# GpSimd's residual addition: 512 columns in each instruction instead of 256

### What does this kernel compute?

```python
def _L0_conv_ref(x, w1, gamma1, beta1, mean1, var1, w2, gamma2, beta2, mean2, var2):
    out = _pad(x)
    out = _conv(bsign(out), bsign(w1))
    out = jax.nn.relu(_bn(out, gamma1, beta1, mean1, var1))
    out = _pad(out)
    out = _conv(bsign(out), bsign(w2))
    out = _bn(out, gamma2, beta2, mean2, var2) + x
    return jax.nn.relu(out)
...
x = x + _L0_conv_ref(_gn(x), ...)
```

### What was edited?

The constant `ADDS` is the number of instructions in which GpSimd adds a whole image; it becomes 2. Each instruction of `add_input` then works on 512 columns. An image takes 2 instructions instead of 4, and a tail image, of which GpSimd adds the first half, 1 instead of 2. The counts that others wait for (`added`) follow from the same constant; waits and the order of instructions stay.

```diff
         FOLD = 5
         SCAL = 9
-        ADDS = 4
+        ADDS = 2
         HALVES = 2
```

### Where does the old version spend its time?

The page is one execution under the profiler, slowest core; times in us unless marked ns, Lnnn a source line. Parts: engine busy times, 40 slices in busy tenths (PEclk is TensorE's granted clock), DMA queues, the critical chain, the costliest instruction groups (busy, mean ns, idle before and its releaser), DMA issues.

```text
span 164.6 us, 2363 instructions
## 1 busy us (share of the span) xinstructions
PE 143.4 (87%) x625; PEld 59.5 (36%) x625; DVE 150.8 (92%) x288; ACT 133.1 (81%) x150; POOL 136.0 (83%) x232
## 2 busy tenths in 40 slices
PE   7766999899999989997999889998999889999400
PEld 2222444334344324442444334433444234444100
DVE  3599999999999999999999999999999969986891
ACT  3437757997999969996999699996999599969640
POOL 1754524981899989999899989998999989999990
PEclk9999999999999999999999999999999999999955
DMA  5999999999998430334133330434033330443488
GB/s 170 356 417 396 347 402 409 368 349 370 416 411 337 165 133 2 127 127 189 66 129 129 127 127 15 167 160 174 1 129 127 127 127 29 165 168 151 162 302 301
DMA packets 10524, 34.49 MB, mean 210 GB/s; under 512 B 1296, under 2 KB 1296, under 8 KB 10512
## 3 DMA queue, kind: packets, MB, share of 16 engines
q1 hardware_dynamic: 10368, 34.35, 53.6%
q10 hardware_dynamic: 144, 0.00, 0.0%
HBM read 17.57 MB, written 16.78 MB: 209 GB/s over the span
## 4 chain that ended last, share of the span: by engine, by line
POOL 66%; DMA 18%; DVE 7%; issue 4%; SPq 1%; DVEq 1%
POOL xs L659 54%; DMA xs<-x 18%; POOL rstd L642 4%; DVE u L434 2%; POOL gtmp L640 2%; DVE diffs L408 2%; DVE xs L457 1%; POOL gtmp L641 1%; POOL mean_shift L645 1%; DVE u L426 1%; DVE bn L362 1%; POOL y_scale L644 1%; POOL gtmp L643 1%; POOL gtmp L639 1%; POOL gtmp L638 1%
## 5 line engine op out<-in xcount | busy, mean ns | idle before, releaser
L659 POOL TENSOR_TENSOR xs<-xs,u 128x256 f32<-128x256 f32 x116 | 101.9, 915 | 0.4 <-ACT u L330 0.4
L746 PE MATMUL acc<-diffs,w_sign 128*128 128x512 bf16 x324 | 80.0, 383 | 1.4 <-DVE diffs L408 1.0
L408 DVE TENSOR_TENSOR diffs<-planes 128x1088 bf16<-128x1088 bf16 x54 | 47.7, 883 | 2.6 <-ACT planes L302 2.5
L287 ACT ACTIVATE planes<-xs,neg_mean 128x1024 bf16<-128x1024 f32 x32 | 36.7, 1148 | 13.0 <-POOL neg_mean L637 10.0
L728 PE MATMUL acc<-planes,w_sum 128*128 128x512 bf16 x162 | 44.5, 383 | 2.9 <-ACT planes L287 1.6
L746 PEld LDWEIGHTS acc<-diffs,w_sign 128*128 128x128 bf16 x324 | 30.7, 97 | 43.6 <-DVE diffs L408 5.3
L362 DVE BATCH_NORM_STATS2 bn<-xs 128x6 f32<-128x512 f32 x64 | 41.7, 676 | 3.3 <-DMA xs<-x 3.3
L434 DVE SCALAR_TENSOR_TENSOR u<-acc,y_scale,xs 128x512 f32<-128x512 f32 x62 | 43.3, 738 | 0.8 <-POOL xs L659 0.7
L330 ACT ACTIVATE u<-u,z_bias,rstd 128x1024 f32<-128x1024 f32 x31 | 38.3, 1236 | 1.6 <-DVE u L434 1.6
L302 ACT ACTIVATE planes<-acc,th_bias 128x1024 bf16<-128x1024 f32 x32 | 35.4, 1106 | 2.2 <-PE acc L706 1.5
L706 PE MATMUL acc<-planes,w_sign 128*128 128x512 bf16 x120 | 29.1, 383 | 5.2 <-ACT planes L287 5.2
(11 more groups left out here) (59 smaller groups left out, 41.6 us busy)
## 6 DMA issues: line engine op xcount, KB each, us to landing
xs<-x SPq DMA_DIRECT2D x31, 512.0 KB, 5.4
out<-xs SPq DMA_DIRECT2D x27, 512.0 KB, 2.6
out<-xs SPq DMA_DIRECT2D x10, 256.0 KB, 2.3
w_raw<-w SPq DMA_DIRECT2D x2, 384.0 KB, 6.3
xs<-x SPq DMA_DIRECT2D x2, 256.0 KB, 2.9
prm_sb<-prm ACTq DMA_DIRECT2D x1, 4.0 KB, 2.9
```

The costliest lines, as they stand in the source:

```text
L287: nc.scalar.activation(even_odd(planes[0][:, j]), by_parity(image(i)), ACT.Sign, bias=neg_mean[:, i:i + 1]).then_inc(planes_ready[0], 1)
L408: nc.vector.tensor_tensor(diffs[l][:, q].rearrange("p e r c -> p e (r c)"), even, odd, ALU.subtract).then_inc(diffs_ready[l], 1)
L659: nc.gpsimd.tensor_tensor(xi, xi, u[:, j, half(h, ADDS)], ALU.add).then_inc(out_ready, 1)
L746: ins = nc.tensor.matmul(sums[:, e, :], w_sign[:, l, e * KW + k, :], diffs[l][:, q, e, :, k:k + W], start=False, stop=(k == KW - 1), skip_ ...
```

### How long did it take before?

| | value |
|---|---|
| time, median of three runs | 166.2 us (165.79 to 166.77) |
| profiled execution: time, span | 166.43 us, 164.6 us |
| VectorE busy | 150.8 us, 92% |
| TensorE busy | 143.4 us, 87% |
| GpSimd busy | 136.0 us, 83% |
| ScalarE busy | 133.1 us, 81% |
| GpSimd's additions (L659) | 116 instructions, 101.9 us busy, 0.4 us idle before them |
| GpSimd's operation on 4 columns (L637) | 195 ns mean of 8 |
| VectorE's combination (L434) | 62 instructions, 43.3 us busy, 0.8 us idle before them |
| chain that ended last: share of L659 | 54% of the span |
| GpSimd's scalars of a batch of four images start (L639 to L640) | at 41.3, 59.3, 77.5, 95.2, 113.4, 131.5 us: one batch in about 18 us |

### Faster or slower?

New time over old: 1.038, so slower.

With additions of 512 columns the kernel takes 172.8 us (median of four runs, 171.37 to 173.06) against 166.2 us before (also four runs): a ratio of 1.038 with a 95% interval of 1.031 to 1.044, so 6.6 us slower. The profiled execution's span grew from 164.6 to 170.6 us.

What follows compares the result with a forecast made beforehand. GpSimd and VectorE, both full from 41 to 142 us and excluding each other by whole instructions, bound the kernel; 10 us of added L408 waits, about half taken back, left 5 us net: 171.5 us, range 166 to 175.5.

Steps and rivals of the forecast that it cites:

- coupled by whole instructions: From 41 to 142 us, L408 and small float32 operations on VectorE wait out GpSimd's running addition; the next addition waits for them.
- The sign: A 4-column VectorE operation takes 683 ns, about as long as one of GpSimd's additions (717 ns at least).
- The addition of 512 columns: On GpSimd, estimated at about 1.24 us: twice 717 ns less 195 ns for a 4-column operation.
- GpSimd would run out of work: With fewer starts, GpSimd is at times without work and leaves VectorE free, taking back about half the loss.
- the strongest way to the other side: GpSimd's pace sets the end; half of 58 x 195 ns is gained: 160.5 us; chance 0.14 for faster by over 0.5%.
- The mis-sized term: On VectorE, L408 after the 1.84 us stretch waits about 0.6 us more; after the 0.64 us stretch, about 0.6 as now.
- About half: Share of VectorE's 10 us extra waiting taken back when GpSimd runs out of work, leaving 5 us net.
- The gross sum of 10 us: VectorE's added L408 waits: up to 0.6 us an image with two L408, three such images a batch, 5.7 batches.
- the 5 us forecast: Net loss over 5.7 batches: 10 us of VectorE waits, about half taken back by GpSimd's idle times.

### Why was the prediction right, and where a term was off?

The forecast was 171.5 us, slower; 172.8 us was measured, within its range of 166 to 175.5. Its mechanism held, but that the time came so near is in part luck: the cost of L408 and the part taken back were both put too high, and two terms were missing.

The main cause, shown: VectorE sets the pace, and its operations with two inputs in SBUF, the on-chip memory that holds the images, wait inside their own busy time until GpSimd's running addition ends. These are the differences of sign planes (L408), VectorE's own additions in the last images (L457) and two small operations on 4 columns for the group norm (L380, L383). The longer addition lengthens these waits by about 1 us in each batch of four images (a batch went from 17.94 to 18.91 us). The two traces show the hold one by one: all 22 of the L408 over 0.76 us before, and all 31 after, began while an addition was running and ended 0.58 to 0.59 us after the end of that addition; the L408 under 0.76 us began with at most 0.13 us of an addition left before and 0.06 us after. L383, where it was held, ended about 0.02 us after an addition in both. Three more runs stand for it. With nearly all of the additions left out, the differences L408 took 0.67 to 0.73 us every time, against up to 1.84 us in the change. With additions of 342 and 341 columns the long and the short L408 changed places (1.25 and 0.72 us where the kernel before had 0.70 and 1.22), as the arrival of L408 within a row of additions requires; the kernel took 167.33 us, a ratio of 1.005. With 512 columns kept in the batches and 256 put back in the last five images the kernel took 171.05 us, a ratio of 1.026 to the kernel before: most of the loss is in the batches.

Point by point:

- That both engines were full and coupled by whole instructions was right. The sign was in VectorE's 4-column operation L383, which took 683 ns before. It took 1,223 ns in the change, and 158 ns where nearly all of the additions were left out.
- The addition of 512 columns was put at 1.24 us; the shortest took 1.256 us.
- That GpSimd would run out of work was right: it now stands idle for 2.50 us a batch, waiting for the group sums of VectorE (`gstat`). That its own pace sets the end, the strongest way to the other side, did not come true; the chain that ended last holds 58% VectorE and 0% GpSimd.
- The mis-sized term is L408's. The prediction saw it come in turn behind a long stretch of other work (1.84 us) and a short one (0.64 us), and gave the one behind the long stretch "up to 0.6 us more" in three images of each batch. It rose by 0.40 us (1.10 against 0.70 us), and in two images; one L408 rose from 1.23 to 1.58 us, two others fell (1.22 to 1.07, 1.05 to 0.72). L408 as a whole costs 0.7 us more in a batch, where the sum had up to 1.8. The first 0.1 us of a wait is free: the addition had 0.51 us left when the L408 of 1.10 us began, which then ended 0.59 us after it, while one that isn't held takes 0.70.
- The step left out of the sum is the small operations' own price. L383 costs 0.54 us more in each batch, nearly as much as all the L408; L380, which came at a better moment, gave back 0.14. The prediction had named such operations as held up and then priced only L408.
- "About half" taken back, because an idle GpSimd leaves VectorE free, was an estimate without a row behind it. It would be 0.9 us a batch; the one L408 that now falls into GpSimd's idle time fell by 0.33 us (1.05 to 0.72). The gross sum of 10 us was too high and the allowance brought it near, which is luck: five batches grew by 4.35 us against the 5 us forecast. Nor do 5 us on 166.2 make 171.5; they make 171.2.
- The last images were not in the sum. The stretch behind the last batch grew by 1.3 us in the profile. Waits of the same kind lie there: the nine L408 took 12.6 us against 7.9 before, and the one that met an addition at its own start 1.84 against 0.73. Most of that went into time in which VectorE had stood idle there, so which of these waits make up the 1.3 us isn't shown.

The Trainium skill, "SBUF — State Buffer", section "SBUF: two separate sides", states this lock: VectorE and GpSimd share one pair of ports, whichever of a VectorE operation with two SBUF inputs and a GpSimd operation that reads SBUF starts first has it for the whole instruction, and "the other fully blocks". The traces agree that one holds the other for a whole instruction: L408 and the addition that started within 0.01 us of each other took 1.84 and 1.27 us in one run, 0.72 and 1.85 us in another; which of two starts so close goes first they do not show. L434, VectorE's combination, which takes one input from PSUM, TensorE's memory for sums, took 738 ns in the mean before and 737 after.

### What carries over to other kernels?

Where GpSimd and VectorE work side by side, the length of a GpSimd instruction can also be a wait for VectorE, here for its operations with two inputs in SBUF: price a longer instruction by what the busier engine waits for, not by the starts that it saves. In this kernel the waits are inside busy time, so look for them in the spread of one form's durations, above all in tiny operations that take as long as the other engine's big ones. And the wait depends on when the held operation arrives within the row of additions: set the stretches between two such operations against multiples of the addition's length, small operations included.

### What did the hardware show beside that?

- A tie costs a whole instruction and went either way: of two starts at 139.62 and 139.63 us the addition went first and L408 took 1.84 us; of two at 139.58, in the kernel with 256 columns put back in the last five images, L408 went first and took 0.72. Within some 20 ns the recorded order of the starts does not tell which: with two additions of 256 columns in an image L408 took 0.72 us though the addition was recorded 22 ns ahead. Two executions with the same instructions up to that point differ by 1.1 us from there on.
- The hold works both ways, on GpSimd's small operations too: the scalars' L641 on 4 columns took 656 ns in the mean from 45 to 142 us in the change, against 241 before. In one batch it took 0.76 us from 98.97 us, 0.01 us behind the start of an L408 that ended at 99.63.
- Columns beyond the start cost GpSimd 2.1 ns each in a float32 addition ((1256 - 717) / 256). The Trainium skill, "GPSIMD Engine Reference", section "Elementwise — side-by-side cycle accounting", has about 2.6 cycles for an element with two inputs, which at its 1.2 GHz is an estimate of 2.2 ns; the trace is close to it.
